# A mixture-of-experts stage reworked: combine logits exponentiated before their transpose, the last four logit tiles and the dispatch taken half by half, GpSimd left out of the dispatch

### Which function is being tuned?

```python
x = x + ga * attention(layernorm(x) * (1 + ca) + sa)       # 2048 tokens x 256, 16 heads, causal
h = layernorm(x) * (1 + cb) + sb
xn, sn = rmsnorm(h, norm_gamma), rmsnorm(slot_embeds, slot_norm_gamma)
logits   = einsum('bnd,esd->bnes', xn, sn)                 # 2048 tokens, 8 experts x 128 slots
dispatch = softmax(logits, axis=1)                         # over the tokens
combine  = softmax(logits.reshape(b, n, e * s), axis=-1)   # over the 1024 slots
slots = einsum('bnd,bnes->besd', xn, dispatch)
eo = gelu(slots @ w1 + b1) @ w2 + b2                       # one 256-1024-256 network per expert
x  = x + gb * einsum('bmd,bnm->bnd', eo, combine)
```

### What was edited?

`L` is laid out with the two halves of the slots (512 each) apart. The own rows of a logit tile are exponentiated with the token maximum as bias as soon as that maximum is there, and the exponentials are turned into `EcT`; the trip of the maxima through DRAM, the 8 subtractions and the 8 exponentials of `EcT` are gone. The last four logit tiles are made as 8 half tiles, the first halves of all four first. The maxima, broadcasts, subtractions, exponentials, dispatch matmuls and sums run for the first half of the slots over all 16 tiles, then for the second. GpSimd takes no part in them. The last layernorm statistics on VectorE are interleaved with the first token maxima, and the token maxima are taken of the own rows alone. The broadcast of the second half's inverse sums comes after the first expert's first matmuls.

```diff
         xn = otok
         xnT = OT
...
-        slot_peak = view(R2, 8192, M)
-        dispatch_sum = [view(R2, 9216 + M * i, M) for i in range(2)]
-        negcb = view(R3, 0, NT * OWN)
+        slot_peak = view(R2, 8192, M).rearrange("p (h m) -> p h m", h=2)
+        dispatch_sum = [view(R2, 9216 + 512 * i, 512) for i in range(2)]
+        Ec = [view(R2, at, M)[0:OWN] for at in (11264, 14336, 15360)]
...
+        HALF_TILES = [(n, mh) for mh in range(2) for n in range(NT - 4, NT)]
...
+        def sums_of(mh, n):
+            return mh * (NT - 1) + n
...
-            sp.wait_ge(s_be, 3)
-            sp.dma_start(negc_park, negcT[:, :]).then_inc(s_ncp, 16)
-            sp.wait_ge(s_ncp, 16)
-            sp.dma_start(negcb, negc_park.rearrange("(o t) p -> o (t p)", o=1).to_broadcast([P, NT * OWN])).then_inc(s_ncl, 16)
...
+                mh, n = divmod(8 * (e + 1) - 1, NT)
+                sp.wait_ge(s_sl, mh * NT + n + 1)
+                sp.wait_ge(s_sum, sums_of(mh, n))
                 load_first(e)
                 load_second(e)
...
+            sp.wait_ge(s_sl, NT + 12)
+            sp.wait_ge(s_sum, sums_of(1, 11))
...
-                    pe.wait_ge(s_ec, E)
...
+            def logits_half(i):
+                n, mh = HALF_TILES[i]
+                pe.wait_ge(s_Lc, NT - 5 if i < 2 else NT - 4 if i < 4 else NT - 4 + i - 3)
+                for k in range(KD):
+                    last = mm(ps[:, (4, 5, 2, 3)[i % 4], :], xnT[:, k, n * P:(n + 1) * P],
+                              snT[:, k, mh * 512:(mh + 1) * 512], start=k == 0, stop=k == 1)
+                last.then_inc(s_L, 1)
+            def turn_combine(n):
+                pe.wait_ge(s_ec, n + 1)
+                if n >= 2:
...
+                for e in range(E):
+                    last = tr(ps[:, 6 + n % 2, e * OWN:(e + 1) * OWN], Ec[n % 3][:, e * P:(e + 1) * P], ident[0:OWN, 0:OWN])
                 last.then_inc(s_lt, 1)
...
-                    last = tr(ps[:, 4 + e // 4, (e % 4) * P:(e % 4 + 1) * P], slot_peak[:, e * P:(e + 1) * P], ident[:, :])
+            def turn_peaks(mh):
+                pe.wait_ge(s_peak, NT - 5 + 4 * (mh + 1))
+                for e in range(4):
+                    last = tr(ps[:, 4 * mh, e * P:(e + 1) * P], slot_peak[:, mh, e * P:(e + 1) * P], ident[:, :])
                 last.then_inc(s_peakt, 1)
+            def broadcast(i):
+                pe.wait_ge(s_dg, i + 1)
+                mm(ps[:, 5 if i else 1, :], ones[:, :], diags[i % 2].rearrange("p r t -> p (r t)"),
+                   start=True, stop=True).then_inc(s_bc, 1)
+            def slot_sums(mh):
+                pe.wait_ge(s_sum, sums_of(mh, NT - 1))
+                for e in range(4):
+                    last = mm(ps[:, 4, e:e + 1], dispatch_sum[mh][:, e * P:(e + 1) * P], ones[:, 0:1], start=True, stop=True)
+                last.then_inc(s_col, 1)
+            def dispatch(mh, n):
+                if mh == 0 and n % 4 == 0:
+                    pe.wait_ge(s_xn, n // 4 + 1)
+                pe.wait_ge(s_ed, mh * NT + n + 1)
+                for k in range(KD):
+                    last = mm(ps[:, 2 * mh + k, :], xn[:, n, k * P:(k + 1) * P], L[:, mh, n, :], start=n == 0, stop=n == NT - 1)
+                last.then_inc(s_sl, 1)
...
-            for n in range(3, NT):
...
-                    turn_logits(n - 4)
-            for v in range(NT - 4, NT):
-                turn_logits(v)
-                if v == NT - 3:
-                    turn_peaks()
...
+                    turn_combine(n - 4)
+            pe.wait_ge(s_xte, 8)
+            logits_half(0)
+            turn_combine(8)
+            for i in (1, 2, 3, 4):
+                logits_half(i)
+            turn_peaks(0)
+            logits_half(5)
+            broadcast(0)
+            turn_combine(9)
+            logits_half(6)
+            logits_half(7)
+            turn_combine(10)
+            pe.wait_ge(s_be, 1)
+            for n in range(NT):
+                dispatch(0, n)
+                if n == 0:
+                    turn_peaks(1)
+                elif n == 1:
+                    turn_combine(11)
+                elif n == 3:
+                    broadcast(1)
+                elif n in (8, 10, 12, 14):
+                    turn_combine(8 + n // 2)
+            for n in range(NT):
+                if n == 0:
+                    pe.wait_ge(s_Lc, NT + 4)
+                dispatch(1, n)
+                if n == 2:
+                    slot_sums(0)
+                elif n == 4:
+                    broadcast(2)
+                elif n == NT - 2:
+                    slot_sums(1)
...
                 if e >= 2:
                     pe.wait_ge(s_eo, e - 1)
...
                               start=j == 0, stop=j == JH - 1)
                 last.then_inc(s_y, 1)
...
             hidden(0)
+            broadcast(3)
...
+            def combine_exponential(n):
+                act.wait_ge(s_Lm, n + 1)
+                if n >= 3:
+                    act.wait_ge(s_lt, n - 2)
+                elif n == 2:
+                    act.wait_ge(s_sq, NC)
+                A(Ec[n % 3].rearrange("p (h m) -> p h m", h=2), L[0:OWN, :, n, :], ACT.Exp, bias=negc[0:OWN, n:n + 1]).then_inc(s_ec, 1)
...
+            def turned_combine(n):
+                act.wait_ge(s_lt, n + 1)
+                nc.scalar.copy(EcT[:, :, n * OWN:(n + 1) * OWN],
+                               ps[:, 6 + n % 2, :].rearrange("p (e t) -> p e t", e=E)).then_inc(s_ltc, 1)
+            def broadcast(i):
+                act.wait_ge(s_bc, i + 1)
+                dst = negMb[:, i * 512:(i + 1) * 512] if i < 2 else rdb[:, (i - 2) * 512:(i - 1) * 512]
+                nc.scalar.copy(dst, ps[:, 5 if i else 1, :]).then_inc(s_be, 1)
+            def dispatch_exponential(mh, n):
+                act.wait_ge(s_eds, mh * NT + n + 1)
+                A(L[:, mh, n, :], L[:, mh, n, :], ACT.Exp).then_inc(s_ed, 1)
...
                         act.wait_ge(s_xtp, 7 + k)
                         A(xnT[:, k, 3 * CH:4 * CH], ps[:, k, :], ACT.Identity, bias=modcol[:, 3 * KD + k, 0:1],
                           scale=modcol[:, 4 * KD + k, 0:1]).then_inc(s_xte, 1)
+                combine_exponential(n - 3)
                 if n >= 4:
-                    turned_logits(n - 4)
-            for v in range(NT - 4, NT):
-                turned_logits(v)
-            def broadcast(i):
-                act.wait_ge(s_bc, i + 1)
-                if i == 2:
-                    nc.scalar.copy(negcT[:, :], ps[0:NT, 4, 0:OWN]).then_inc(s_be, 1)
-                else:
-                    dst = negMb[:, i * 512:(i + 1) * 512] if i < 2 else rdb[:, (i - 3) * 512:(i - 2) * 512]
-                    nc.scalar.copy(dst, ps[:, 4 + i % 2, :]).then_inc(s_be, 1)
-            act.wait_ge(s_L, 16)
+                    turned_combine(n - 4)
+            logits_half_tile(0)
+            combine_exponential(9)
+            turned_combine(8)
+            logits_half_tile(1)
+            combine_exponential(10)
+            logits_half_tile(2)
+            logits_half_tile(3)
+            logits_half_tile(4)
+            logits_half_tile(5)
             broadcast(0)
-            broadcast(1)
+            turned_combine(9)
+            dispatch_exponential(0, 0)
+            combine_exponential(11)
+            dispatch_exponential(0, 1)
+            logits_half_tile(6)
+            logits_half_tile(7)
+            dispatch_exponential(0, 2)
+            turned_combine(10)
+            dispatch_exponential(0, 3)
+            dispatch_exponential(0, 4)
+            turned_combine(11)
+            for n in range(5, NT):
+                dispatch_exponential(0, n)
+                if n == 7:
+                    broadcast(1)
+                elif n in (8, 10, 12, 14):
+                    combine_exponential(8 + n // 2)
+                elif n in (11, 13, 15):
+                    turned_combine(12 + (n - 11) // 2)
             for n in range(NT):
-                if n == 6:
+                dispatch_exponential(1, n)
+                if n == 1:
...
+            act.wait_ge(s_sl, 2 * NT)
+            act.wait_ge(s_sum, sums_of(1, NT - 1))
...
+                if e == 0:
+                    broadcast(3)
...
-            for n in range(2, NT, 3):
-                pool.wait_ge(s_Lm, n + 1)
-                G.tensor_tensor(out=L[:, n, :], in0=L[:, n, :], in1=negMb, op=ALU.add).then_inc(s_edg, 1)
-                if n >= 8:
-                    pool_sum(n - 6)
-            for n in (NT - 5, NT - 2):
-                pool_sum(n)
...
+            def peak_over_half_tile(i):
+                n, mh = HALF_TILES[i]
+                dve.wait_ge(s_Lc, NT - 4 + i + 1)
+                dve.wait_ge(s_peak, NT - 5 + i if i % 4 else NT - 5)
+                V.tensor_tensor(out=slot_peak[:, mh, :], in0=slot_peak[:, mh, :], in1=L[:, mh, n, :], op=ALU.max).then_inc(s_peak, 1)
...
+                dve.wait_ge(s_Lc, n + 1 if n < NT - 4 else n + 5)
```

(170 more changed lines are left out.)

73 lines of the change are left out of this document (15 added, 58 removed).

### What does the profiler show before the change?

The page is one execution under the profiler, slowest core; times in us unless marked ns, Lnnn a source line. Parts: engine busy times, 40 slices in busy tenths (PEclk is TensorE's granted clock), DMA queues, the critical chain, the costliest instruction groups (busy, mean ns, idle before and its releaser), DMA issues.

```text
span 790.5 us, 11324 instructions; the slowest of 8 cores (785.2 to 790.5 us)
## 1 busy us (share of the span) xinstructions
PE 735.9 (93%) x4374; PEld 374.3 (47%) x4374; DVE 554.9 (70%) x1013; ACT 407.5 (52%) x772; POOL 130.0 (16%) x131
## 2 busy tenths in 40 slices
PE   3888889599999999999999999999999989999998
PEld 3454433224344444344343443552544434469986
DVE  3688699498888878788977888576189499810022
ACT  1355345366767767666766777467333442452210
POOL 3389200003100000000000000033060084100000
PEclk9999899799999999999999999999999999999999
DMA  7756400900027000082000300010000014527601
GB/s 192 236 168 190 134 2 2 148 15 4 1 41 127 25 1 2 1 126 40 1 3 1 108 2 1 8 34 0 1 15 1 0 28 140 178 107 248 231 14 40
DMA packets 32921, 51.69 MB, mean 65 GB/s; under 512 B 2800, under 2 KB 27883, under 8 KB 32155
## 3 DMA queue, kind: packets, MB, share of 16 engines
q1 hardware_dynamic: 30276, 39.01, 15.5%
q10 hardware_dynamic: 2304, 10.91, 8.1%
q0 software_dynamic: 288, 1.05, 0.5%
HBM read 42.17 MB, written 7.54 MB: 63 GB/s over the span
## 4 chain that ended last, share of the span: by engine, by line
PE 70%; DVE 16%; POOL 4%; DMA 3%; issue 3%; ACT 3%; SPq 1%; ACTq 0%; DVEq 0%
PE ps L844 15%; PE ps L824 12%; PE ps L733 9%; DVE pm L1528 8%; PE ps L954 7%; PE ps L1060 4%; PE ps L744 4%; PE ps L1072 4%; DVE R L1758 2%; DVE R L1764 2%; PE ps L889 2%; DMA R<-in_L_attn_Wq_dram 2%; POOL R L1334 2%; ACT R L1197 2%; PE ps L828 2%
## 5 line engine op out<-in xcount | busy, mean ns | idle before, releaser
L1528 DVE TENSOR_REDUCE pm<-ps 128x1 f32<-128x512 f32 (+4 forms) x640 | 342.2, 601 | 66.8 <-PE ps L733 42.4
L1197 ACT ACTIVATE R<-ps 128x512 f32<-128x512 f32 (+1 forms) x560 | 291.5, 597 | 168.5 <-PE ps L824 109.7
L824 PE MATMUL ps<-R 99*128 99x512 bf16 (+3 forms) x640 | 207.6, 350 | 11.5 <-DMA R<-nrow 9.0
L733 PE MATMUL ps<-R 96*128 96x512 bf16 x384 | 143.6, 386 | 3.9 <-DVE pm L1528 2.7
L844 PE MATMUL ps<-R 128*17 128x512 f32 (+3 forms) x1280 | 132.9, 534 | 0.0
L824 PEld LDWEIGHTS ps<-R 99*128 99x128 bf16 x640 | 60.3, 97 | 62.8 <-ACT R L1197 28.1
L733 PEld LDWEIGHTS ps<-R 96*128 96x128 bf16 x384 | 37.1, 98 | 77.1 <-DVE pm L1528 45.2
L1342 POOL CAST negp<-negm 128x16 bf16<-128x16 f32 x16 | 3.1, 196 | 388.1 <-DVE negm L1547 388.1
L844 PEld LDWEIGHTS ps<-R 128*17 128x17 f32 x1280 | 29.6, 97 | 70.2 <-issue 44.2
L1036 PE MATMUL ps<-R 128*128 128x512 f32 x128 | 59.2, 623 | 3.1 <-ACT R L1274 3.1
L954 PE MATMUL ps<-snT,R 128*128 128x512 f32 x128 | 58.6, 602 | 0.0
(11 more groups left out here) (159 smaller groups left out, 840.6 us busy)
## 6 DMA issues: line engine op xcount, KB each, us to landing
R<-in_L_ffn_w_dram SPq DMA_DIRECT2D x16, 1024.0 KB, 6.7
R<-q_parts ACTq DMA_DIRECT2D x3, 768.0 KB
R<-k_parts ACTq DMA_DIRECT2D x3, 768.0 KB
q_parts<-R SPq DMA_DIRECT2D x4, 512.0 KB, 3.6
k_parts<-R SPq DMA_DIRECT2D x4, 512.0 KB, 3.2
R<-in_L_attn_x_dram SPq DMA_DIRECT2D x1, 2048.0 KB, 9.8
R<-q_parts ACTq DMA_DIRECT2D x3, 512.0 KB
R<-k_parts ACTq DMA_DIRECT2D x3, 512.0 KB
```

Of the source, the lines that this page charges most:

```text
L733: last = mm(ps[:, bank, :], qt(4 * c + r), kt(4 * kc, 4), start=True, stop=True)
L824: last = mm(bank[:, i * w:(i + 1) * w], kst[g % 2][0:BROWS, h0 + i, j * P:(j + 1) * P], qst[g % 2][0:BROWS, h0 + i, (c + 1) * CH - w:(c + ...
L1197: A(Eb[s % ESLOTS][:, h0:h0 + n, 0:w], ps[:, u % NST, 0:n * w].rearrange("p (n w) -> p n w", n=n), ACT.Exp, scale=SCALE).then_inc(s_ex, 1)
L1528: mx = lambda o, i: V.tensor_reduce(o, i, AX.X, ALU.max)
```

### How long did it take before?

| | before |
|---|---|
| time, median of 3 | 795.97 us |
| the profiled execution, span of its slowest core (core 7) | 790.5 us |
| spans of the 8 cores | 785.2 to 790.5 us |
| granted TensorE clock, median of die 0 / die 1 | 0.958 / 0.972 |
| TensorE busy | 735.9 us, 93% |
| VectorE / ScalarE / GpSimd busy | 554.9 / 407.5 / 130.0 us |

### What was predicted before the run?

The prediction took TensorE's 63.2 us of work to bound last logits to first expert; with 1 us of stalls, 64.2 replaces 74.7. The moved broadcast costs 1.0, so the gain is 9.5 to 10 us: 786 us, range 780 to 792.

### What happened to the run time?

Faster: a run takes 1.1% less time than it did.

The changed kernel takes 787.16 us (median of five runs, 785.84 to 840.16) against 795.97 us before (793.06 to 874.29). The ratio is 0.9893 with a 95% interval of 0.986 to 0.9926: 8.5 us less, 5.9 to 11.1.

The account below looks back on a forecast made before the run.

Parts of the forecast that it names:

- The main cause: TensorE no longer waits, above all at the start of the dispatch.: Dispatch start: first half's maxima worked out while TensorE makes the second halves of the last four logit tiles, four times 1.8 us.
- From the last logits to the first expert 64.2 us in place of 74.7.: Last logits to first expert: 63.2 us of TensorE work plus 1 us of stalls, 64.2 us in place of 74.7.
- at the pace of VectorE: Dispatch before the change: claimed to run at the pace of VectorE, whose operations are stretched while GpSimd works; no separate size.
- GpSimd out of the dispatch is a relief.: Dispatch: the change takes all of GpSimd's work away, which had stretched VectorE's operations; no separate size given.
- VectorE keeps ahead by about 6 us.: Last logits to first expert after the change: VectorE needs 54 us against TensorE's 63.2, so it keeps ahead by about 6 us.
- The clock has no term.: Logits to first expert: the prediction counted dispatch tiles at full clock, 3.43 us each, and gave falls of TensorE's clock no size.
- What moves among the logits nets out.: Logit stage: work moved among the logits was claimed to net out, adding nothing to the time.
- The broadcast behind the first expert's first matmuls costs 1.0 us.: Start of the experts: the broadcast moved behind the first expert's matmuls was claimed to cost 1.0 us.
- Slower by 22 us if the handoffs held each half tile.: Dispatch, strongest opposing case: shift, exponential and matmul handoffs hold 32 half tiles to 2.4 us, not 1.7; kernel about 808 us.

### Why was the prediction right in its time, and where a step of it failed?

The prediction was 786 us, in a range of 780 to 792; the time is 787.16. Its sum for the stretch from the last logits to the first expert came out to 0.2 us. Its picture of what slowed the dispatch before was wrong in one point, and a term that it put at nothing measured 1.4 us. Below, the stage is the time from the first logit matmul to the first expert matmul: 143.7 us before on the mean of the eight cores, 135.3 after.

- *The main cause: TensorE no longer waits, above all at the start of the dispatch.* The prediction had the maxima of the first half of the slots worked out behind the last logit tiles. It holds. Before, TensorE idled 4.7 us on every core between its work on the last logits and the first dispatch matmul, and 1.5 us on the mean ahead of the slot sums; after the change it idles 0.67 us in the whole stage. With the waits went the falls of its clock behind them, worth 2.6 us on the mean core; its own work shrank by 0.3 us. With the changed kernel's start put back in sequence (all logits, then maxima, broadcasts, first subtraction) the stage grew from 135.3 to 139.7 us on seven cores and to 138.0 on the eighth, and the time from 787.16 to 792.45 us. By the ratios to the kernel before, 0.9893 and 0.9948, that is 4.4 of the 8.5 us, so about half of the gain is shown to be the order of the start.
- *From the last logits to the first expert 64.2 us in place of 74.7.* Measured on the profiled core: 64.0 in place of 74.7. This stretch is TensorE's own work now: no dispatch matmul waited.
- *The dispatch before ran "at the pace of VectorE".* This step failed. In the kernel before, 96 dispatch matmuls took 41.47 us, the same as in a version in which VectorE alone did GpSimd's share and TensorE waited for no sum. VectorE's lateness showed once, ahead of the slot sums: 1.2 us on five cores, 2.9 on the two whose clock had stayed up at the start, nothing on the one whose clock had stayed low longest. Giving GpSimd's 9 operations to VectorE (0.9964 of the time before), leaving out the 8 subtractions of the token maxima (0.9953), or both (0.9969) each gained 2.5 to 3.7 us, alike within their intervals, so there was one wait to remove. The sum was not hurt, because it was built on TensorE's work and not on VectorE's.
- *GpSimd out of the dispatch is a relief.* It holds. In the kernel before it was worth 2.9 us by itself. In the changed kernel it is what keeps the start hidden: with GpSimd adding on a scratch tile beside it, TensorE waited 5.01 us for the second half's maxima and 7 of the 8.5 us were gone. A VectorE addition of 1024 columns took 3.37 us beside GpSimd and 1.21 without.
- *VectorE keeps ahead by about 6 us.* The forecast's own counts, 54 us for VectorE and 63.2 for TensorE, differ by 9, and it doesn't say how 6 comes of them. At the end it was 6.9 us (VectorE's last sum ends at 685.5 us, TensorE comes at 692.4). In the middle it was less: the first half's last sum was 4.7 us early, and with 9.1 us of additions put on VectorE the stage grew by 4.6 us at least, at the first half's sums and their broadcast.
- *The clock has no term.* Before, TensorE's granted clock fell to the 1.2 GHz level behind waits; the fall behind the wait for the sums cost 1.7 us on two cores, one of them the profiled one, and 3.4 on a third. No core of the changed kernel has such a fall in this stage, which is 135.3 us on all eight where it was 142.8 to 146.3. The forecast got this without naming it, since it subtracted work at full clock from 74.7 us, read on a core with two falls. That part of the agreement is luck: with the start put back in sequence a last gap of 2.16 us was enough to be followed by a fall on seven cores of eight.
- *What moves among the logits nets out.* This term was put at nothing and measured 1.4 us: from the first logit to the end of the last 71.5 us against 70.0. TensorE has 0.67 us of waiting for the first diagonal there, and a peak transposition and a broadcast more for one turned tile less.
- *The broadcast behind the first expert's first matmuls costs 1.0 us.* The stretch from the first expert on grew by 0.4 us (85.5 to 85.9 on six cores). This gave back 0.6 of the 1.4 us.
- *Slower by 22 us if the handoffs held each half tile.* It didn't happen: 40 matmuls in a row took 17.17 us, 0.43 us each, which is the rate of a whole tile before, 3.43 us for 8.

On the profiled core the forecast of 9.5 to 10 us stands against 10.7 - 1.4 - 0.4 = 8.9. The mean core gained 143.7 - 135.3 - 0.4 = 8.0 us by the profiles (the 0.4 is the growth behind the first expert on six of the cores), and the timed ratio of 0.9893 says 8.5, with 5.9 to 11.1 as its interval.

The overlap has a page: the Trainium skill, "SBUF — State Buffer", section "Who interferes with whom", says that a VectorE instruction with two inputs in SBUF contends with a GpSimd instruction that reads SBUF, and that a reduction on this chip does not. The traces agree on both: additions of 512 columns went from 0.67 to 2.34 us beside GpSimd, the reduction of the token maxima stayed at 1.20 us.

### What carries over to other kernels?

When a softmax needs a maximum over all tiles before the first tile can be used, split the other axis: the maximum of one half can be had while the matrix engine makes the other half, and most of the chain of small handoffs disappears behind it (4.7 us of idling became 0.67 here). Count the matrix engine's own work first and treat the busier engines' load as a bound, then look for the single place where they meet, since two reliefs of one wait don't add. When slack is measured, measure it at each meeting point in each engine's order; here 7 us at the end was about 4.5 in the middle.

### What was unexpected of the hardware?

- Two elementwise engines were slower than one. GpSimd's 9 operations, 10.9 us of VectorE's work at 1.21 us, stretched VectorE's own by 17 us: its 29 subtractions and sums took 52.4 us (11 of 2.00, 10 of 1.65 and 8 of 1.75 us on the mean), and at 1.21 us each would have taken 35.1.
- The stretch isn't a ratio. Beside GpSimd's additions of 1024 columns, a VectorE addition of 1024 columns took 3.37 us (1.21 alone) and one of 512 columns 2.34 us (0.67 alone). GpSimd's own additions took 3.3 us in the first case and 2.27 in the second: in both, a VectorE addition took about as long as the GpSimd addition beside it.
- The clock behind a wait is not decided by the wait alone. Behind the same 3.12 us of idling, the same 16 matmuls took 7.11, 8.80 or 9.99 us on different cores of one execution (GpSimd's work given to VectorE); 1.2 us of idling in the kernel before was followed by a fall on core 7 (8 matmuls in 5.38 us) and by none on core 0 (3.68 us). A wait removed therefore gains its own length and, on some cores, 1.7 to 3 us more.
- An early fall cost nothing while another wait followed. In the kernel before, the first 16 dispatch matmuls took 7.11, 8.80 or 10.16 us, and the slot sums started 51.6 us after the first dispatch matmul on every core: the low clock only shortened the wait for VectorE's last sum.
